# First attention: causal zeros by GpSimd after the exponentials, root by GpSimd's power, summed outputs copied by VectorE

## The edit

GpSimd writes zeros over the diagonal blocks of the exponentials (keys later than the query), and TensorE's products with the values wait for it; the mask products on TensorE are gone, and one signal per group stands for two. VectorE only adds epsilon to the variances; GpSimd raises them to the power -0.5. VectorE copies the summed outputs in place of ScalarE. VectorE's order: the addition of the batch's first half now comes ahead of the second norm.

```diff
@@ -509,7 +509,8 @@
         xv = tmp("xv", [P, 2, KT, H, 32])
         hl = tmp("hl", [P, 2, 2, KT, H, 2, HD], F16)
         qk = tmp("qk", [P, 2, 2, T], F16)
-        e = tmp("e", [P, 4, 2, 384])
+        e = tmp("e", [P, 4, 2, 2 * T])
+        power = tmp("power", [P, 2 * KT])
         oT = tmp("oT", [P, 2, T])
         an = tmp("an", [P, KT, 8, HD])
         rec = tmp("rec", [P, KT, 8])
@@ -526,7 +527,7 @@
         S = {n: sem("a0_" + n) for n in (
             "feat_in0", "feat_in1", "featT_turned", "featT_ready", "h0_summed", "h0_ready", "xv_ready", "hi_ready",
-            "parts_ready", "qk_turned", "qk_ready", "scored", "exp_ready", "valued", "oT_ready",
+            "parts_ready", "qk_turned", "qk_ready", "scored", "exp_ready", "masked", "var_ready", "root_ready", "valued", "oT_ready",
             "back_turned", "back_used", "h1_ready", "x2_ready", "xT_turned", "xT_ready", "h1_out0", "h1_out1",
             "xT_out0", "xT_out1", "dve_step", "dve_waited", "pe_waited", "pool_waited", "h1_begun", "init", "x2_seen", "amax_ready")}
         G4, PR = 4, 8
@@ -564,9 +565,21 @@
                 g = nc.gpsimd
                 g.memset(xv[:].rearrange("p s k h d -> p (s k h) d")[:, :, HD:32], 0.0).then_inc(S["init"], 1)
                 pool.wait_ge(S["init"], 1)
+                g.memset(power[:], -0.5).then_inc(S["init"], 1)
+                pool.wait_ge(S["init"], 2)
                 g.memset(xv[:].rearrange("p s k h d -> p (s k h) d")[:, :, HD:HD + 1], 1.0).then_inc(S["init"], 1)
-                def body(at):
+                def causal(at, g4):
+                    for n in (2 * g4, 2 * g4 + 1):
+                        wait(pool, S["exp_ready"], at.count(PR, n + 1))
+                        pool.sem_inc(S["pool_waited"], 1)
+                        diagonal = e[:, n % 4].rearrange("p h (b q) -> p (h b) q", q=T)[:, :, 0:P]
+                        g.affine_select(out=diagonal, in_=diagonal, pattern=[[0, 4], [1, P]], base=0, channel_multiplier=-1,
+                                        compare_op=ALU.is_ge, fill=0.0).then_inc(S["masked"], 1)
+                def h1_copied(at):
                     wait(pool, S["h0_ready"], at.count(1, 1))
                     wait(pool, S["x2_ready"], at.count(1, -1))
@@ -575,11 +588,33 @@
                     pool.sem_inc(S["pool_waited"], 1)
                     g.tensor_copy(h1[:, at.slot], h0[:, at.slot]).then_inc(S["h1_begun"], 1)
-                over_batches(pool, body, 3, 1)
+                def roots(n, i0, i1):
+                    wait(pool, S["var_ready"], n)
+                    c = slice(i0 * KT, i1 * KT)
+                    g.tensor_tensor(norm.y[:, c], norm.var[:, c], power[:, c], ALU.pow).then_inc(S["root_ready"], 1)
+                def body(at):
+                    has_this = at.j is not None or at.off < NB
+                    has_second = at.j is not None or at.off + 2 < NB
+                    has_last = at.j is not None or at.off > 0
+                    if has_this:
+                        causal(at, 0)
+                        h1_copied(at)
+                        causal(at, 1)
+                    roots(at.count(1, 3), 0 if has_last else 1, 2 if has_second else 1)
+                    if has_this:
+                        causal(at, 2)
+                        causal(at, 3)
+                roots(1, 1, 2)
+                roots(2, 1, 2)
+                over_batches(pool, body, 3, 2)
+                body(At(NB))
                 pool.wait_ge(S["amax_ready"], 1)
                 g.partition_all_reduce(G.scale[:, 0:1], amax[:, 0:1], P, RMAX).then_inc(S["init"], 1)
-                pool.wait_ge(S["init"], 3)
+                pool.wait_ge(S["init"], 4)
             @block.tensor
             def _(pe):
@@ -621,18 +656,12 @@
                         for swapped in range(2):
                             for h in range(4):
                                 r = slice(32 * h, 32 * h + 32)
-                                mm(psS[:, h, o0:o0 + T - q0], qk[r, g % 2, 0, k0:k0 + P], qk[r, g % 2, swapped, q0:T],
-                                   start=k0 == 0 and swapped == 0, stop=False, skip_group_check=True)
-                    for h in range(4):
-                        ins = mm(psS[:, h, :].rearrange("p (b q) -> p b q", q=T)[:, :, 0:P],
-                                 G.identb[:], G.causal[:].unsqueeze(1).broadcast_to([P, 2, P]),
-                                 start=False, stop=True, skip_group_check=True)
-                        if h % 2 == 1:
-                            ins.then_inc(S["scored"], 1)
+                                ins = mm(psS[:, h, o0:o0 + T - q0], qk[r, g % 2, 0, k0:k0 + P], qk[r, g % 2, swapped, q0:T],
+                                         start=k0 == 0 and swapped == 0, stop=swapped == 1, skip_group_check=True)
+                    ins.then_inc(S["scored"], 1)
                 def values(at, g):
-                    wait(pe, S["exp_ready"], at.count(PR, 2 * g + 2))
+                    wait(pe, S["masked"], at.count(PR, 2 * g + 2))
                     if g % 2 == 0:
                         wait(pe, S["oT_ready"], at.count(2, g // 2))
@@ -729,22 +758,16 @@
                 def qk_copied(at, g):
                     wait(act, S["qk_turned"], at.count(G4, g + 1))
-                    wait(act, S["scored"], at.count(PR, 2 * g - 2))
+                    wait(act, S["scored"], at.count(G4, g - 1))
                     a.copy(qk[:, g % 2], psQ[:, 0:2]).then_inc(S["qk_ready"], 1)
                 def exps(at, g):
+                    wait(act, S["scored"], at.count(G4, g + 1))
+                    wait(act, S["valued"], at.count(G4, g - 1))
                     for pr in range(2):
                         n = 2 * g + pr
-                        wait(act, S["scored"], at.count(PR, n + 1))
-                        wait(act, S["valued"], at.count(G4, g - 1))
-                        a.activation(e[:, n % 4], psS[:, 2 * pr:2 * pr + 2, 0:384], ACT.Exp,
+                        a.activation(e[:, n % 4, :, 0:384], psS[:, 2 * pr:2 * pr + 2, 0:384], ACT.Exp,
                                      scale=ATT_SCALE).then_inc(S["exp_ready"], 1)
-                def oT_copied(at, half):
-                    wait(act, S["valued"], at.count(G4, 2 * half + 2))
-                    wait(act, S["back_turned"], at.count(2, half))
-                    a.copy(oT[:], psO[:]).then_inc(S["oT_ready"], 1)
                 def xT_copied(at):
                     wait(act, S["xT_turned"], at.count(1, 1))
@@ -753,11 +776,8 @@
                 def body(at):
                     has_next = at.j is not None or at.off + 1 < NB
-                    has_last = at.j is not None or at.off > 0
                     exps(at, 0)
                     qk_copied(at, 2)
-                    if has_last:
-                        oT_copied(at.plus(-1), 1)
                     if has_next:
                         high(at.plus(1))
                     exps(at, 1)
@@ -767,7 +787,6 @@
                     exps(at, 2)
                     if has_next:
                         qk_copied(at.plus(1), 0)
-                    oT_copied(at, 0)
                     if at.j is not None or at.off > 1:
                         xT_copied(at.plus(-2))
                     exps(at, 3)
@@ -785,7 +804,6 @@
                 qk_copied(At(0), 0)
                 qk_copied(At(0), 1)
                 over_batches(act, body, 3, 3)
-                oT_copied(At(NB - 1), 1)
                 xT_copied(At(NB - 2))
                 xT_copied(At(NB - 1))
@@ -809,6 +827,17 @@
                     steps.go(v.tensor_copy(swapped[:, :, 1], part[:, :, 0]))
                     steps.after(v.tensor_tensor(part[:, :, 1], src, part[:, :, 0], ALU.subtract))
                     v.tensor_copy(swapped[:, :, 0], part[:, :, 1]).then_inc(S["parts_ready"], 1)
+                def oT_copied(at, half):
+                    wait(dve, S["valued"], at.count(G4, 2 * half + 2))
+                    wait(dve, S["back_turned"], at.count(2, half))
+                    v.tensor_copy(oT[:], psO[:]).then_inc(S["oT_ready"], 1)
+                def variances(i0, i1):
+                    c = slice(i0 * KT, i1 * KT)
+                    v.tensor_scalar(norm.var[:, c], norm.aggr[:, c, 1], EPS, None, ALU.add).then_inc(S["var_ready"], 1)
                 def added(at, half):
@@ -843,7 +872,10 @@
                     has_next = at.j is not None or at.off + 1 < NB
                     has_second = at.j is not None or at.off + 2 < NB
                     has_last = at.j is not None or at.off > 0
+                    if has_last:
+                        oT_copied(last, 1)
                     if has_next:
+                        wait(dve, S["root_ready"], at.count(1, 2))
                         norm0(nxt)
                     if has_last:
                         added(last, 1)
@@ -855,21 +887,22 @@
                     if has_last:
                         wait(dve, S["h1_ready"], last.count(1, 1))
```

(13 more changed lines are left out.)

## What the kernel has to compute

```python
h = _L0_tok_ref(x, L0_tok_consts, L0_tok_W, L0_tok_b)
h = h + _L0_attn_ref(_layernorm(h, axis=-1))          # the change is in here
h = h + _L0_ffn_ref(_layernorm(h, axis=-1), ...)      # this layer norm's rows too
...
def _L0_attn_ref(x):                                  # 16 heads of 16, q = k = v = x
    w = jnp.einsum('bhqd,bhkd->bhqk', q, k) / jnp.sqrt(jnp.asarray(hd, x.dtype))
    w = jnp.where(causal[None, None, :, :], w, mask_value)
    w = jax.nn.softmax(w, axis=-1)
    out = jnp.einsum('bhqk,bhkd->bhqd', w, v)
def _layernorm(x, axis=-1, eps=1e-05):
    return (x - m) / jnp.sqrt(v + eps)
```

## Where the time went without the edit

| | |
|---|---|
| median of 3 runs | 3814.27 us |
| the profiled execution, its own time | 3820.88 us |
| its span in the profile | 3819.1 us |
| PE, DVE, ACT, POOL busy in the span | 85%, 73%, 57%, 13% |
| first attention, stretch 400 to 600 us: PE, DVE, ACT, POOL busy | 182.09, 151.72, 176.72, 11.23 us |
| granted TensorE clock in that stretch | 1.00 of full |
| TensorE's mask products (L628), 200 to 800 us | 776, 118.4 us |
| ScalarE's copies of the summed outputs (L747), 200 to 800 us | 97, 58.3 us |
| VectorE's wait for the product turned back (L818), 200 to 800 us | 48 times, 86.6 us |

### One profiled run, no edit

The page is one execution under the profiler, slowest core; times in us unless marked ns, Lnnn a source line. Parts: engine busy times, 40 slices in busy tenths (PEclk is TensorE's granted clock), DMA queues, the critical chain, the costliest instruction groups (busy, mean ns, idle before and its releaser), DMA issues. The chain is left out here.

```text
span 3819.1 us, 108934 instructions
## 1 busy us (share of the span) xinstructions
PE 3245.4 (85%) x38931; PEld 2570.4 (67%) x38931; DVE 2787.5 (73%) x6392; ACT 2185.5 (57%) x3298; POOL 512.6 (13%) x985
## 2 busy tenths in 40 slices
PE   1799999997998887888799999972999999999997
PEld 1465656555887775776677777762777777777775
DVE  8577777776667999788799999977555555555553
ACT  1688888886556776788444444431444444444443
POOL 1000000000002676000000000000122212221221
PEclk6899999999999999999899999995999999999998
DMA  2111111113777887888666666641223222222231
GB/s 69 47 49 49 44 49 49 49 43 112 256 255 253 320 321 286 309 322 321 219 214 220 223 215 216 217 175 48 88 82 98 83 86 96 82 91 90 82 99 34
DMA packets 191454, 569.34 MB, mean 149 GB/s; under 512 B 21793, under 2 KB 60066, under 8 KB 191394
## 3 DMA queue, kind: packets, MB, share of 16 engines
q1 hardware_dynamic: 191394, 568.55, 42.6%
HBM read 278.01 MB, written 290.46 MB: 149 GB/s over the span
## 5 line engine op out<-in xcount | busy, mean ns | idle before, releaser
L741 ACT ACTIVATE a_e<-a0ps_scores 128x768 f32<-128x768 f32 x512 | 386.8, 807 | 64.5 <-PE a0ps_scores L628 59.6
L896 PE MATMUL pps_ps<-p_xhl,w_upT_hi 128*128 128x256 f16 x1536 | 258.2, 275 | 64.1 <-DVE p_xhl L911 63.9
L896 PE MATMUL sps_ps<-s_xhl,w_upT_hi 128*128 128x256 f16 x1536 | 256.5, 274 | 60.0 <-DVE s_xhl L911 60.0
L1347 PE MATMUL dps_down<-w_downT_hi,d_ohl 128*128 128x256 f16 x1536 | 264.0, 274 | 15.2 <-DVE d_ohl L1473 15.2
L896 PE MATMUL gps<-g_xhl,w_gateT_hi 128*128 128x256 f16 x1536 | 255.0, 274 | 13.6 <-DVE g_xhl L911 13.6
L1136 POOL TENSOR_TENSOR s_gs<-s_gi,s_sq 128x1536 int32<-128x1536 int32 x64 | 221.2, 3457 | 103.7 <-DVE s_sq L1115 103.7
L643 PE MATMUL a0ps_values<-a_e,a_xv 128*32 128x256 f32 (+1 forms) x4096 | 220.8, 333 | 0.2 <-ACT a_e L741 0.2
L896 PEld LDWEIGHTS pps_ps<-p_xhl,w_upT_hi 128*128 128x128 f16 x1536 | 146.1, 98 | 98.3 <-ACT p_ui L1209 49.1
L896 PE MATMUL pps_ps<-p_xhl,w_upT_lo 128*128 128x256 f16 x768 | 210.6, 274 | 0.0
L1347 PE MATMUL dps_down<-w_downT_lo,d_ohl 128*128 128x256 f16 x768 | 210.4, 274 | 0.0
L896 PE MATMUL gps<-g_xhl,w_gateT_lo 128*128 128x256 f16 x768 | 210.1, 274 | 0.0
(11 more groups left out here) (288 smaller groups left out, 8678.1 us busy)
## 6 DMA issues: line engine op xcount, KB each, us to landing
gate_dram<-g_gate SPq DMA_DIRECT2D x64, 768.0 KB, 3.6
s_gate<-gate_dram SPq DMA_DIRECT2D x64, 768.0 KB, 4.9
gated_dram<-s_gs SPq DMA_DIRECT2D x64, 768.0 KB, 3.6
p_gs<-gated_dram SPq DMA_DIRECT2D x64, 768.0 KB, 5.0
prod_dram<-p_prod SPq DMA_DIRECT2D x64, 768.0 KB, 3.7
d_prod<-prod_dram SPq DMA_DIRECT2D x64, 768.0 KB, 5.8
kv_dram<-d_kv SPq DMA_DIRECT2D x64, 768.0 KB, 3.7
b_kv<-kv_dram SPq DMA_DIRECT2D x64, 768.0 KB, 4.6
```

What stands on the lines that cost most here:

```text
L741: a.activation(e[:, n % 4], psS[:, 2 * pr:2 * pr + 2, 0:384], ACT.Exp, scale=ATT_SCALE).then_inc(S["exp_ready"], 1)
L896: ins = mm(out[:, t], w[:, dh, t * P:(t + 1) * P], x[:, dh, :], start=n == 0, stop=n == 3 * DH - 1)
L1347: ins = mm(psD[:, u, kt, :], ohl[:, u, part, t, cols], w[:, t, :], start=n == 0, stop=n == 3 * FT - 1)
```

## On the chip

New time over old: 1.020, so slower.

The changed kernel takes 3892.4 us (median of 4 runs, 3891.13 to 3894.16), the kernel before 3815.07 us beside it: 77 us more, a ratio of 1.020 (95% interval 1.0188 to 1.0212). The profiled execution took 3891.26 us with a span of 3889.5 us.

What follows compares the result with a forecast made beforehand. A loop through GpSimd's root and VectorE's variance was taken to bound the first attention's 64 batches. Later products less missing mask products gave +0.3 us, VectorE's hold-up +0.45: +0.75 us x 64 = +48 us, so 3862 us, range 3790 to 3920.

Steps and rivals of the forecast that it cites:

- GpSimd's order closes a loop: First attention: GpSimd's root waits for VectorE's variance ahead of group 2's zeros, so products with group 2's values start 1.0 us later.
- The root's length: GpSimd's root after the variance: about 0.25 us, an estimate, within 2.1 us from variance to products with group 2's values.
- Two fills and the hand-overs: GpSimd's stretch before the products with group 2's values: two 128x512 fills at about 0.70 us each, hand-overs about 0.3.
- GpSimd beside VectorE: First attention: GpSimd's zeros of group 1 fall beside VectorE's addition and parts and slow them, +0.45 us a batch.
- What the missing mask products give back: TensorE's mask products gone from the first attention's loop: about 0.7 us back per batch, a little over one group's 0.61.
- The other side: Variance early enough that GpSimd is never held; loop through ScalarE and scores about 0.6 us shorter a batch; faster 0.23.

## Review

### Why the prediction was right in direction, and where its sizes were off

Forecast were 3862 us (3790 to 3920) and slower; measured were 3892.4 us against 3815.07, 77 us slower where 48 were forecast. The forecast added three terms for a batch: the products with the values start later (+1.0 us), the mask products are missing (-0.7) and VectorE is held up by GpSimd (+0.45).

**GpSimd's order closes a loop: right.** The forecast said that the root, placed between the zeros of group 1 and group 2, waits for VectorE's variance and so ties the products with the values of group 2 to it. In the trace of the changed kernel GpSimd idles 3.70 us until the variance, and the products start 2.49 us after it where they had started 1.10 us after. With the zeros of group 2 put ahead of the root the kernel took 3863.4 us, 29 less.

**The root's length: the step that was mis-sized.** It was put at 0.25 us, an estimate that no row of the trace before bears out, for an instruction of 128x4; the power took 1.01 us. In the same place a product of the same shape took 0.20 us, and the kernel 3861.7 us. Two fills and the hand-overs were a little cheaper than forecast (1.23 us for two fills, and under 0.1 us a hand-over), so the stretch from the variance to the products grew by 1.39 us and not by 1.0.

**GpSimd beside VectorE: right in kind, too small.** Forecast were 0.45 us a batch; the stretch from VectorE's reciprocal over the addition, the split of the next q and k into 16-bit parts and the moments to the variance grew from 4.60 to 5.31 us. It was not only the addition (0.42 to 0.70): a two-byte copy of 0.285 us took 0.72.

**What the missing mask products give back: right.** Forecast were 0.7 us; the stretch from the scores of group 0 to those of group 1 gave 0.27 us and the one from there to TensorE's turning back 0.40, together 0.67.

Between one batch of the changed kernel (13.76 us) and one of the kernel before (12.32) the sum is 1.39 + 0.71 - 0.67 + 0.01 = +1.44 us; the 0.01 is the turning back itself. Averaged over pairs of batches it is 13.71 against 12.37 us, +1.34, and 60 to 64 batches make the 80.6 us that the first attention grew by.

**The main cause is the zeros on GpSimd, by both of their costs.** With the fills cut to a quarter of their columns and all else as changed (so part of the causal zeros is left out), the kernel took 3816.05 us, that is 76 of the 77 us less: 0.64 us a batch through the queue ahead of the products, 0.61 us through VectorE. That the time came back to that of the kernel before does not make the rest free: the products still start 1.85 us after the variance (1.10 before the change), and the missing mask products pay for it. Neither order nor root alone explains the loss, since each, mended alone, uncovered a second path: TensorE waits 1.5 to 2 us for the parts that VectorE makes late, its granted clock then drops to half in most batches, and its next products run late. With the zeros of group 2 ahead of the root a batch at the full clock took 12.78 us and most others 13.4 us or more; with the short product in place of the root it was 12.87 to 12.98 and 13.4 us. With the zeros ahead of the root and the copies back on ScalarE, batches at the full clock took 11.98 us and those after a drop 13.4 us, and the kernel 3862.2 us. In the changed kernel as it stands the drop costs almost nothing: batches at clock 1.00 and 0.87 both take 13.65 to 13.79 us, and only the one in which it fell took 14.78.

**The other side, 3776 us if GpSimd were never held:** it rested on a loop 0.6 us shorter a batch. The batches of 11.98 us (0.34 under the 12.32 before) show that part of that gain exists. Only about one batch in nine of that run had it, and no kernel run here was faster than the one before.

**Left out of the forecast:** the copies of the summed outputs on VectorE, and the one signal for two. In the changed kernel the copies cost nothing on balance (put back on ScalarE: 3890.9 us), though most batches were then 0.2 us shorter and one in seven or eight 1.0 us longer. With the mask product back on TensorE and no zeros on GpSimd the kernel still took 3850.6 us, 36 us over before: the trace shows the copy between the variance and the turning back (products 1.50 us after the variance, before 1.10), and the exponentials waiting for all four mask products (2.66 us between two scores, before 2.52). Neither was undone alone. Not tried: the zeros kept in full on GpSimd while VectorE is undisturbed; so what the queue alone costs in full width is known only from the timelines.

### What to carry to other kernels

Work moved to an idle engine is not free when that engine runs in order: look for an instruction in its program that waits for the far end of the same round, since everything behind it then joins that chain. Here GpSimd was 13% busy, and 3.70 us of waiting plus 1.01 us of root stood ahead of what TensorE needed. When one term is taken out and half the gain comes, compare single rounds of the same run: two lengths in one run (11.98 and 13.4 us), read beside the granted clock, named the second limit where the medians of three different kernels (3862, 3862, 3863 us) hid it. The same holds for a change that seems to do nothing: with the copies back on ScalarE the total stayed, and the batches did not.

### What the runs showed of the hardware

- GpSimd's power on 128x4 elements took 1.01 us, a product of two tensors of that shape 0.20 us; a fill of 128x512 took 0.635 us at the median, one of 128x128 about 0.31 us, so a quarter of the elements costs half the time.
- VectorE's two-byte copy of 128x512 (0.285 us alone) took 0.72 us beside the fills, and its addition of 128x256 0.70 in place of 0.42. A subtraction with both inputs in SBUF took 0.68 us with and without, as it began when the fills had ended.
- After the same wait of 1.96 us the granted clock stayed at 1.00 in one batch and fell in the next; the 16 products with the values then took 1.51 us in place of 0.86. Where the same wait was 0.70 us (the kernel before) or 1.18 us (fills of a quarter of the columns), the clock stayed at 1.00 from 200 to 800 us.
